# An adaLN block on one core: attention values by half rows beside the other half's logits, the shift transpose one quad later, loops written out, and the feed-forward quantised in one set of 960 columns

## The chip, the cores and the metric

One core of a Trainium2 chip runs the kernel. The metric is the time on the device in microseconds (us) of one execution; lower is better. The engines are named as in the profile: PE (TensorE), PEld (its weight loads), DVE (VectorE), ACT (ScalarE), POOL (GpSimd), SP (SyncE).

## What is computed

The block is a transformer block with adaptive layer norm, for 4 batches of 2048 rows of 256 columns; 16 heads of 16 columns; a feed-forward of 704 columns whose inputs and weights go through blockwise FP4.

```python
def fp4_quant_dequant(x):                       # blocks of 16 along the last dim
    scale = jnp.max(jnp.abs(xb), axis=-1, keepdims=True) / 6.0
    scale = jnp.maximum(scale, jnp.float32(1e-12))
    xn = xb / scale
    idx = jnp.searchsorted(_MID, jnp.abs(xn))
    q = _GRID[idx] * jnp.sign(xn) * scale
def _L0_attn_ref(x, w_in, offsets, amplitudes, sharpness):
    logits = jnp.einsum('bhld,bhmd->bhlm', q, k) * scale + bias[None]
    attn = jax.nn.softmax(logits, axis=-1)
    out = jnp.einsum('bhlm,bhmd->bhld', attn, v)
def _L0_ffn_ref(x, w_gate, w_up, w_down):
    h = jax.nn.silu(fp4_linear(x, w_gate)) * fp4_linear(x, w_up)
    return fp4_linear(h, w_down)
h = _layernorm(x, axis=-1) * (1 + ca) + sa
x = x + ga * _L0_attn_ref(h, ...)
h = _layernorm(x, axis=-1) * (1 + cb) + sb
return x + gb * _L0_ffn_ref(h, ...)
```

`bias` depends only on the head and on the difference of the two positions (a Toeplitz matrix).

## The kernel before, in words

The program has three stages: a set-up (modulation, tables, projections q, k, v into DRAM), attention, and the feed-forward.

**Attention** runs 16 heads x 4 batches x 4 chunks of 512 queries: 256 steps. A step makes 16 key tiles (128 keys each) of transposed logits: keys on the partitions, the chunk's 512 queries along the columns. The softmax needs a shift per query that is at least near the row's maximum. It is found two steps ahead (`LEAD`): PE computes untransposed logits (`max_item`, line 769) into two slots of `p_max`, DVE adds the bias and takes maxima (`row_half`, line 983; `merge`, 992), POOL makes the shift rows (`row_shift`, 1057 to 1065). PE transposes them into a bank of `p_log` (`shift_rows`, 806), ACT copies the 8 rows out (`copy_shift`, 939, tile `shiftT`), and SP writes them by four DMAs into the stacked query rows `q_st` (`store_shift`, 722), so that a later product subtracts them. PE begins a step only when these DMAs of its chunk have landed (the wait on `s_shrow` in `pair`).

On PE a step is four *quads* of four key tiles, written out by hand in `step` (815). A quad has two halves. A half makes two tiles, one in each half of the array's rows (`r` 0 or 1): `log_products` (780) for both, then `log_bias` (789) for both, four matmuls of 32 columns each, side by side. Then comes one item of the maxima, `max_item`. After the two halves of a quad come the values: `values` (799) multiplies the exponentials of four tiles in fp32, `probs`, with `v_st`, as four tiles of 128 rows x 32 columns side by side, into `p_acc`. They lag by two quads: quads 2 and 3 do tiles 0 to 7 of their own step, quads 0 and 1 of the next step do tiles 8 to 15 (`late`). After quad 1 two more entries follow: `out_rows` (812) transposes the finished sums `accT` of the step before last, and `shift_rows` transposes the next step's shifts.

```python
POS_OUT, POS_SHIFT = 2 * QUAD, 2 * QUAD + 1
last = nc.tensor.matmul(p_acc[g * VW:(g + 1) * VW, :], v_st[:, u, kt, :], probs[:, kt, :],
                        start=(j == 0), stop=(j == NQ - 1), tile_position=(0, g * VW))
```

Logit tiles and these two entries take turns in three banks of `p_log` (`take_bank`, 757). ACT reads the tiles in order, `exp_tile` (921), 16 a step; after the eighth it copies `p_acc` (`copy_acc`, 926), then the transposed output (`copy_out`, 932), then the shifts. A quad's first exponential waits until PE has read the old `probs` (`s_pv`), and the first value group of a step, in quad 2, waits until `p_acc` is copied (`s_acc`). DVE's reciprocal (997) and POOL's sums and `finish` (1072 to 1087) add the result to `X`. POOL also loads the next head's tables (`load_tables`, 695 and 697) in four steps of a head. The order of each engine's work is written by hand. Most steps run in hardware loops (`Fori`) of one pair of batches (8 steps) or one head, and their waits compare semaphores with registers.

**Feed-forward.** 64 tiles of 128 rows go through a software pipeline (`turn` on each engine, lines 1224 to 1343). Per tile: ACT normalises (1229), POOL modulates (1263, 1266), DVE quantises the 256 columns of tile t+2 and the 704 hidden columns of tile t in two interleaved sets of nine operations (`quantise`, 118 to 156, tiles `a_...` and `b_...`), PE transposes and multiplies (1320, 1328, 1335, 1343), ACT takes the sigmoid linear unit and copies `up`, POOL multiplies them (`hh`, 1271), and POOL applies the gain and adds the residual.

## Time and profile before

| what | value |
|---|---|
| median of 3 runs | 5067.43 us (5065.45 to 5081.51) |
| the profiled execution's own time | 5066.95 us |
| its span in the trace | 5065.2 us |
| set-up, up to about | 471 us |
| attention, 256 steps | 471 to 4310 us |
| set-up of the feed-forward | 4310 to 4347 us |
| feed-forward, 64 tiles | 4347 to 5065 us |

The profiled execution stands for the others: its time is 0.5 us from their median. Busy times of PE add up records that overlap where matmuls lie side by side in the array, so its share can be full while its work isn't. In rows of groups the columns are line, engine, operation, tiles out and in with their shapes and the count, then busy us and mean ns of one, then the idle time before them and what ended it. A row of a timeline has start in us, length in us, engine, line, operation, tiles and count, and in brackets the idle time before it and what ended that; SPq is SP's queue of DMA issues, PEq PE's own sequencer. A row of windows has the window and its length in us, busy us (and instructions) of PE, PEld, DVE, ACT and POOL in this order, then the granted clock of PE as a share of the full one, the mean share of the DMA engines, and GB/s.

### The profile page before, as it was taken

The numbers are of one execution on the slowest core, as the hardware profiler recorded it, in microseconds if no ns is written. First come the engines' busy times: TensorE is split into PE (matmuls) and PEld (weight loads), VectorE is DVE, ScalarE is ACT, GpSimd is POOL, SyncE is SP. The second block draws the span as 40 slices with busy tenths as digits, with TensorE's granted clock in tenths as the row PEclk, the third lists the DMA queues.
The fourth block names the chain that finished last, engine by engine and source line by source line (L and its number), as shares of the span: only waits on it lengthen the run. The fifth ranks groups of instructions, "written<-read, shape, count | busy, mean of one in ns | idle before, by whom it ended". The sixth has DMA issues, their size and how long they took to land. (4 is left out here: it accounts for less than half of the span.)

```text
span 5065.2 us, 174119 instructions
## 1 busy us (share of the span) xinstructions
PE 4137.7 (82%) x61952; PEld 1685.3 (33%) x61952; DVE 3418.0 (67%) x6184; ACT 2881.8 (57%) x5540; POOL 1023.9 (20%) x2509
## 2 busy tenths in 40 slices
PE   2495788888888888888888888888888888588888
PEld 1362222222222222222222322232222222355555
DVE  7435566666666666666666766676666665789888
ACT  1253566666666666666666666666666666233332
POOL 0001111111111111111111111111111111355554
PEclk6697999999999999999999999999999999799999
DMA  2243101010111111110101010111111100000000
GB/s 88 89 160 95 41 17 42 18 45 22 40 25 36 30 30 36 24 43 22 43 18 42 17 42 18 41 28 39 24 35 30 30 17 10 35 11 12 11 12 14
DMA packets 235834, 180.99 MB, mean 36 GB/s; under 512 B 164705, under 2 KB 217825, under 8 KB 232673
## 3 DMA queue, kind: packets, MB, share of 16 engines
q1 hardware_dynamic: 226418, 118.78, 8.8%
q0 software_dynamic: 6144, 49.16, 4.2%
q8 instruction: 529, 8.67, 0.7%
q10 hardware_dynamic: 2544, 2.76, 0.2%
q14 instruction: 199, 1.63, 0.1%
HBM read 124.92 MB, written 44.64 MB: 33 GB/s over the span
## 5 line engine op out<-in xcount | busy, mean ns | idle before, releaser
L983 DVE CUSTOM_DVE_ANT_0 half_out<-p_max,sum_tab 128x1024 bf16<-128x1024 f32 x2048 | 2501.2, 1224 | 1302.3 <-PE p_max L769 1265.4
L921 ACT ACTIVATE probs<-p_log 128x512 f32<-128x512 f32 x4096 | 2224.7, 595 | 1210.8 <-PE p_log L789 1095.8
L780 PE MATMUL p_log<-q_st,k_st 50*32 50x512 f16 x16384 | 1359.6, 391 | 505.6 <-PEq L757 437.3
L789 PE MATMUL p_log<-bias_tab,pick 64*32 64x512 f16 x16384 | 1129.2, 389 | 23.7 <-issue 22.3
L769 PE MATMUL p_max<-k_st,q_st 48*32 48x512 f16 x16384 | 1085.1, 388 | 73.7 <-DMA k_st<-k_scr 35.1
L799 PE MATMUL p_acc<-probs,v_st 128*32 128x512 f32 x8192 | 1128.7, 620 | 3.8 <-issue 3.3
L780 PEld LDWEIGHTS p_log<-q_st,k_st 50*32 50x32 f16 x16384 | 408.5, 90 | 1776.9 <-issue 1680.9
L1057 POOL TENSOR_SCALAR neg_max<-row_max 128x4 f32<-128x4 f32 x256 | 56.0, 219 | 2142.3 <-DVE row_max L992 2142.3
L769 PEld LDWEIGHTS p_max<-k_st,q_st 48*32 48x32 f16 x16384 | 339.5, 93 | 264.0 <-issue 141.2
L1320 PE MATMUL p_gu<-wguT,xqT 128*128 128x352 f32 x1024 | 347.1, 496 | 3.4 <-ACT xqT L1243 3.4
L799 PEld LDWEIGHTS p_acc<-probs,v_st 128*32 128x32 f32 x8192 | 164.8, 108 | 418.1 <-issue 418.1
L789 PEld LDWEIGHTS p_log<-bias_tab,pick 64*32 64x32 f16 x16384 | 243.7, 89 | 57.2 <-issue 51.9
L1320 PEld LDWEIGHTS p_gu<-wguT,xqT 128*128 128x128 f32 x1024 | 206.9, 208 | 119.3 <-issue 31.4
L1080 POOL TENSOR_TENSOR o_n<-o_sum,den 128x64 f32<-128x64 f32 x256 | 75.0, 293 | 632.4 <-DVE den L997 632.4
L926 ACT COPY accT<-p_acc 128x512 f32<-128x512 f32 x256 | 149.9, 586 | 90.9 <-PE p_acc L799 90.6
L1234 ACT COPY up<-p_gu 128x704 f32<-128x704 f32 x64 | 47.7, 746 | 258.6 <-PE p_gu L1320 258.6
L1328 PE MATMUL p_dn<-wdT,hqT 128*128 128x256 f32 (+1 forms) x768 | 190.5, 390 | 1.9 <-ACT hqT L1250 1.9
L812 PEld LDWEIGHTS p_log<-ident,accT 128*128 128x128 f32 x1024 | 107.9, 141 | 216.6 <-issue 216.3
L1271 POOL TENSOR_TENSOR hh<-gs,up 128x704 f32<-128x704 f32 x64 | 135.8, 2122 | 200.4 <-ACT gs L1235 186.4
L983 DVE DVE_READ_ACCUMULATOR2_ANT half_max<- 128x1 f32 x2048 | 170.4, 83 | 0.0
L812 PE MATMUL p_log<-ident,accT 128*128 128x128 f32 x1024 | 169.2, 288 | 0.1
L1328 PEld LDWEIGHTS p_dn<-wdT,hqT 128*128 128x128 f32 (+1 forms) x768 | 141.5, 191 | 50.4 <-issue 21.2
(142 smaller groups left out, 3028.8 us busy)
## 6 DMA issues: line engine op xcount, KB each, us to landing
sum_tab<-g_sum_scr POOLq DMA_DIRECT2D x64, 496.0 KB, 4.9
q_st<-q_scr SPq DMA_DIRECT2D x384, 64.0 KB, 2.1
k_st<-k_scr SPq DMA_DIRECT2D x384, 64.0 KB, 2.1
q_st<-shiftT SPq DMA_DIRECT2D x1024, 1.0 KB
bias_tab<-g_scr POOLq DMA_DIRECT2D x64, 254.0 KB, 5.3
q_scr<-part SPq DMA_DIRECT2D x32, 384.0 KB, 2.4
k_scr<-part SPq DMA_DIRECT2D x32, 384.0 KB, 2.7
X<-in_L_attn_x SPq DMA_DIRECT2D x16, 512.0 KB, 9.0
```

The source lines that it names most:

```text
L769: last = nc.tensor.matmul(p_max[g * COLS:(g + 1) * COLS, slot, r * CH:(r + 1) * CH], q_st[r * ROWS:r * ROWS + STACK, u, at + g * COLS:at + ...
L780: nc.tensor.matmul(p_log[g * COLS:(g + 1) * COLS, bank_of(POS_LOG[kt]), :], k_st[r * ROWS:r * ROWS + rows, u, at:at + COLS], q_st[r * ROWS ...
L789: last = nc.tensor.matmul(p_log[g * COLS:(g + 1) * COLS, bank_of(POS_LOG[kt]), :], pick[r * ROWS:(r + 1) * ROWS, :], bias_tab[r * ROWS:(r ...
L799: last = nc.tensor.matmul(p_acc[g * VW:(g + 1) * VW, :], v_st[:, u, kt, :], probs[:, kt, :], start=(j == 0), stop=(j == NQ - 1), tile_posi ...
L812: last = nc.tensor.transpose(p_log[:, bank, t * P:(t + 1) * P], accT[:, pr, t * P:(t + 1) * P], ident[:])
L921: nc.scalar.activation(probs[:, kt, :], p_log[:, bank_of(POS_LOG[kt]), :], ACT.Exp).then_inc(s_bank, 1)
L926: nc.scalar.copy(accT[:, pr, :], p_acc[:, :]).then_inc(s_acc, 1)
L983: nc.vector.tensor_tensor_reduce(out=half_out[:, hf, :], in0=p_max[:, hf, :], in1=sum_tab[:, hs, at:at + HW], scale=1.0, scalar=-3.0e38, o ...
L1080: nc.gpsimd.tensor_tensor(o_n[:], o_sum[:, :, 0:HD], den[:].unsqueeze(2).broadcast_to((P, TPC, HD)), ALU.mult).then_inc(s_norm, 1)
L1271: nc.gpsimd.tensor_tensor(hh[:, v, :].rearrange("p (a c) -> p a c", a=2), gs[:, v], up[:, v], ALU.mult).then_inc(s_hh, 1)
L1320: last = nc.tensor.matmul(p_gu[:, k, 0:HALF], xqT[:, v, f, :], wguT[:, f, k * HALF:(k + 1) * HALF], start=(f == 0), stop=(f == FC - 1))
L1328: last = nc.tensor.matmul(p_dn[:, 0:D], hqT[0:rows, v, k, :], wdT[0:rows, k, :], start=(k == 0), stop=(k == FT - 1))
```

## The change

Attention on PE. `values` takes a row half `r`: a value group is now four tiles of 64 rows x 32 columns, and a quad has two groups, one in each half. The group of half r stands between the products and the bias of a logit tile, and both logit tiles of that half of the quad are made in the other row half, one after the other. Each value group waits until the one before it is done (`s_pv`). The wait for `s_acc` moves with the first group of quad 2 to a place between the products and the bias of tile 8. The output transposes stay after quad 1; the shift transpose and its copy on ACT move to the end of quad 2 (`POS_SHIFT`). All loops over heads and pairs of batches are written out on all engines, so waits compare with constants.

Feed-forward. DVE quantises 960 columns at once (256 of tile t+3, 704 of tile t) by nine operations that depend on each other, one set instead of two. DVE also does the modulation, the product of the two hidden halves (from PSUM) and the residual (from PSUM). POOL has no work in the loop: the gain goes into the down weights `wdg` before it, by eight POOL products. All eight transposes of a turn go to one PSUM tile, and ACT copies it in two operations. There are 67 turns.

```diff
-        POS_OUT, POS_SHIFT = 2 * QUAD, 2 * QUAD + 1
+        POS_OUT, POS_SHIFT = 2 * QUAD, 3 * QUAD + 1
         ENTRIES = NT + 2
-        POS_LOG = [kt if kt < POS_OUT else kt + 2 for kt in range(NT)]
+        POS_LOG = [kt + (kt >= 2 * QUAD) + (kt >= 3 * QUAD) for kt in range(NT)]
...
-                    with sp.Fori(1, H - 1) as h:
+                    for h in range(1, H - 1):
                         head(h, False, False)
...
-                    def values(u, j):
-
+                    def values(r, u, j, before):
+
+                        if before is not None:
+                            pe.wait_ge(s_pv, ready(before))
+                            pe.sem_inc(s_pturn, 1)
                         for g in range(QUAD):
                             kt = j * QUAD + g
-                            last = nc.tensor.matmul(p_acc[g * VW:(g + 1) * VW, :], v_st[:, u, kt, :], probs[:, kt, :],
-                                                    start=(j == 0), stop=(j == NQ - 1), tile_position=(0, g * VW))
+                            last = nc.tensor.matmul(p_acc[g * VW:(g + 1) * VW, :], v_st[r * ROWS:(r + 1) * ROWS, u, kt, :],
+                                                    probs[r * ROWS:(r + 1) * ROWS, kt, :],
+                                                    start=(j == 0 and r == 0), stop=(j == NQ - 1 and r == 1),
+                                                    tile_position=(r * ROWS, g * VW))
                         last.then_inc(s_pv, 1)
...
                             for half in range(2):
+                                with_values, with_log = half, 1 - half
...
-                                    log_products(x, u, c, kt)
-                                for x in range(2):
-                                    log_bias(x, hs, c, j * QUAD + 2 * half + x)
+                                    log_products(with_log, u, c, kt)
+                                    if x == 0:
+                                        if not late:
+                                            if j == 2 and half == 0:
...
+                                                pe.wait_ge(s_acc, free1(i))
+                                                pe.sem_inc(s_pturn, 1)
+                                            n = 2 * (j - 2) + half
+                                            values(with_values, u, j - 2, 2 * NQ * i + n - 1 if n else None)
+                                        elif not begins:
+                                            values(with_values, pu, j + 2, 2 * NQ * (i - 1) + 2 * (j + 2) + half - 1)
+                                    log_bias(with_log, hs, c, kt)
...
                             if j == 1:
                                 take_bank()
                                 if not (known and i < LEAD):
                                     out_rows(c % 2, bank_of(POS_OUT))
+                            if j == 2:
                                 take_bank()
                                 if follows:
                                     shift_rows(i + 1, (c + 1) % 2, bank_of(POS_SHIFT))
...
                                     exp_tile(i, kt)
-                                    if kt == POS_OUT - 1:
+                                    if kt == 2 * QUAD - 1:
...
+                                    if kt == 3 * QUAD - 1:
                                         if not (known and i == STEPS - 1):
                                             copy_shift(i + 1, entry(i, POS_SHIFT), (c + 1) % 2, bank_of(POS_SHIFT),
...
+                    for b in range(B):
+                        gain = mod_row[:, GB, b, :].unsqueeze(1).broadcast_to((P, full, D))
+                        nc.gpsimd.tensor_tensor(wdg[:, b, 0:full, :], wdT[:, 0:full, :], gain, ALU.mult)
...
+                            nc.vector.tensor_tensor(src[:, D:], gs[:], p_gu[:, FF:FW], ALU.mult).then_inc(s_hh, 1)
...
+                        nc.vector.tensor_tensor(res[:, v, :], p_dn[:, 0:D], row(X[:, bass.ds(t, 1), :]), ALU.add).then_inc(s_res, 1)
...
+                        dve.wait_ge(s_step, n * QOPS + 7)
+                        nc.vector.tensor_tensor(xn[:], xn[:], big[:], ALU.add).then_inc(s_step, 1)
+                        dve.wait_ge(s_step, n * QOPS + 8)
+                        nc.vector.tensor_tensor(xn[:], xn[:], big[:], ALU.subtract).then_inc(s_step, 1)
```

On PE, the second half of a quad stood like this before, with the value group of all rows behind the maxima; a name in brackets is the semaphore that the instruction waits for:

```order
L780 MATMUL p_log<-q_st,k_st 32x512 [waits s_bank]
L780 MATMUL p_log<-q_st,k_st 32x512 x3
L780 MATMUL p_log<-q_st,k_st 32x512 [waits s_bank]
L780 MATMUL p_log<-q_st,k_st 32x512 x3
L789 MATMUL p_log<-bias_tab,pick 32x512 x8
L769 MATMUL p_max<-k_st,q_st 32x512 [waits s_slot]
L769 MATMUL p_max<-k_st,q_st 32x512 x7
L799 MATMUL p_acc<-probs,v_st 32x512 x4
```

And now, in quad 2 (its first half waits for `s_acc` at the place of `s_pv`):

```order
L780 MATMUL p_log<-q_st,k_st 32x512 [waits s_oc]
L780 MATMUL p_log<-q_st,k_st 32x512 x3
L802 MATMUL p_acc<-probs,v_st 32x512 [waits s_pv]
L802 MATMUL p_acc<-probs,v_st 32x512 x3
L789 MATMUL p_log<-bias_tab,pick 32x512 x4
L780 MATMUL p_log<-q_st,k_st 32x512 [waits s_bank]
L780 MATMUL p_log<-q_st,k_st 32x512 x3
L789 MATMUL p_log<-bias_tab,pick 32x512 x4
L769 MATMUL p_max<-k_st,q_st 32x512 [waits s_slot]
L769 MATMUL p_max<-k_st,q_st 32x512 x7
L811 MATMUL p_log<-ident_h,shift 8x128 [waits s_bank,s_sh]
```

The values (now line 802) moved from behind the maxima to between the products and the bias of a tile, with a wait of their own, and the shift transpose (now 811) closes this quad.

On ACT the middle of a step, from the last exponential of quad 1 to the first of quad 2, was this, with register instructions (ISA) ahead of each operation:

```order
L921 ACTIVATE probs<-p_log 128x512 [waits s_log]
L925 ISA
L926 COPY accT<-p_acc 128x512 [waits s_pv]
L930 ISA
L931 ISA [waits s_log]
L932 COPY o_raw<-p_log 128x272 [waits s_osum]
L937 ISA
L938 ISA [waits s_log]
L939 COPY shiftT<-p_log 8x128 [waits s_shrow1]
L949 ISA
L920 ISA [waits s_pv]
L921 ACTIVATE probs<-p_log 128x512 [waits s_log]
```

It is now:

```order
L921 ACTIVATE probs<-p_log 128x512 [waits s_log] x3
L926 COPY accT<-p_acc 128x512 [waits s_pv]
L932 COPY o_raw<-p_log 128x272 [waits s_osum,s_log]
L921 ACTIVATE probs<-p_log 128x512 [waits s_log,s_pv]
L921 ACTIVATE probs<-p_log 128x512 [waits s_log] x3
L939 COPY shiftT<-p_log 8x128 [waits s_shrow1,s_log]
L921 ACTIVATE probs<-p_log 128x512 [waits s_log,s_pv]
```

Four exponentials now stand between the output copy and the shift copy, and the register instructions are gone.

On DVE a turn of the feed-forward was a pair of sets; its first eight rows (the rest goes on in pairs to line 156):

```order
L132 TENSOR_REDUCE a_max<-h 128x16 [waits s_hh,s_ht,s_xq,s_hq,s_xt,s_h2]
L132 TENSOR_REDUCE b_max<-hh 128x44
L135 TENSOR_SCALAR a_max<-a_max 128x16 [waits s_adv]
L135 TENSOR_SCALAR b_max<-b_max 128x44 [waits s_bdv]
L138 RECIPROCAL a_inv<-a_max 128x16 [waits s_adv]
L138 RECIPROCAL b_inv<-b_max 128x44 [waits s_bdv]
L141 TENSOR_TENSOR a_xn<-h,a_inv 128x256 [waits s_adv]
L141 TENSOR_TENSOR b_xn<-hh,b_inv 128x704 [waits s_bdv]
```

The whole turn is now:

```order
L1233 TENSOR_TENSOR h<-h,mod_row 128x256 [waits s_h0]
L1237 TENSOR_TENSOR src<-gs,p_gu 128x704 [waits s_gs]
L1240 TENSOR_TENSOR src<-h,mod_row 128x256 [waits s_mod]
L1226 TENSOR_TENSOR res<-p_dn,X 128x256 [waits s_out0,s_dn]
L1249 TENSOR_REDUCE top<-src 128x60 [waits s_hh,s_step]
L1251 TENSOR_SCALAR top<-top 128x60 [waits s_step]
L1253 RECIPROCAL inv<-top 128x60 [waits s_step]
L1255 TENSOR_TENSOR xn<-src,inv 128x960 [waits s_step]
L1257 TENSOR_SCALAR big<-xn 128x960 [waits s_step]
L1260 TENSOR_SCALAR big<-big 128x960 [waits s_step]
L1262 TENSOR_TENSOR xn<-xn,big 128x960 [waits s_step]
L1264 TENSOR_TENSOR xn<-xn,big 128x960 [waits s_step]
L1268 TENSOR_TENSOR qd<-xn,top 128x960 [waits s_t,s_step]
```

Four products of other engines came to DVE, and each of the wide operations waits for the one before it.

## Rows read from the trace of the kernel before

**Rows 1.** The page: span, busy time of each engine, and one group of part 5.

```profile
span 5065.2 us, 174119 instructions
...
PE 4137.7 (82%) x61952; PEld 1685.3 (33%) x61952; DVE 3418.0 (67%) x6184; ACT 2881.8 (57%) x5540; POOL 1023.9 (20%) x2509
...
L799 PE MATMUL p_acc<-probs,v_st 128*32 128x512 f32 x8192 | 1128.7, 620 | 3.8 <-issue 3.3
```

**Rows 2.** Busy time by window: attention, feed-forward.

```profile
471.00:4310.00 3839.00, 3269.34 (x58495) 1106.82 (x58495) 2524.95 (x4574) 2509.88 (x4863) 644.37 (x2162) 0.97 0.13 30
...
4347.00:5065.00 718.00, 608.53 (x2304) 408.21 (x2304) 626.71 (x1152) 224.03 (x447) 364.41 (x319) 0.93 0.04 12
```

**Rows 3.** PE's timeline in one step.

```profile
3002.86 0.41 PE L780 MATMUL p_log<-q_st,k_st 50*32 50x512 f16 x8
3003.08 0.40 PE L789 MATMUL p_log<-bias_tab,pick 64*32 64x512 f16 x8
...
3004.26 0.40 PE L780 MATMUL p_log<-q_st,k_st 50*32 50x512 f16 x4 [0.36 <-PEq L757]
...
3005.03 1.07 PE L799 MATMUL p_acc<-probs,v_st 128*32 128x512 f32 x8
3006.02 0.41 PE L780 MATMUL p_log<-q_st,k_st 50*32 50x512 f16 x8
...
3012.36 0.66 PE L812 MATMUL p_log<-ident,accT 128*128 128x128 f32 x4
...
3013.09 0.40 PE L780 MATMUL p_log<-q_st,k_st 50*32 50x512 f16 x4
```

**Rows 4.** ACT's timeline of the same step and the next one's first copy.

```profile
3003.52 2.30 ACT L921 ACTIVATE probs<-p_log 128x512 f32<-128x512 f32 x4 [0.86 <-PE p_log L789]
...
3012.49 0.58 ACT L926 COPY accT<-p_acc 128x512 f32<-128x512 f32 x1 [0.33 <-PE p_acc L799]
...
3013.13 0.39 ACT L932 COPY o_raw<-p_log 128x272 f32<-128x272 f32 x1
3013.41 0.25 ACT L939 COPY shiftT<-p_log 8x128 f16<-8x128 f16 x1
...
3026.74 0.59 ACT L926 COPY accT<-p_acc 128x512 f32<-128x512 f32 x1 [0.33 <-PE p_acc L799]
```

**Rows 5.** Timeline of the first step; SP's issues in a later one.

```profile
467.54 0.25 ACT L939 COPY shiftT<-p_log 8x128 f16<-8x128 f16 x1 [52.58 <-PE p_log L806]
...
467.82 2.60 SPq L722 DMA_DIRECT2D q_st<-shiftT  x4
...
471.72 0.92 PE L780 MATMUL p_log<-q_st,k_st 50*32 50x512 f16 x8 [4.22 <-PEq L757]
...
2999.91 2.44 SPq L722 DMA_DIRECT2D q_st<-shiftT  x4
```

**Rows 6.** PE's timeline at a disturbed step; the window behind it.

```profile
2513.39 0.40 PE L780 MATMUL p_log<-q_st,k_st 50*32 50x512 f16 x4 [2.92 <-PEq L757]
...
2515.00:2521.70 6.70, 6.00 (x72) 1.40 (x66) 2.79 (x6) 2.42 (x5) 0.60 (x3) 0.50 0.22 62
```

**Rows 7.** Groups by line of DVE and POOL: feed-forward, and two of the set-up.

```profile
L153 DVE TENSOR_TENSOR b_xn<-b_xn,b_tmp 128x704 f32<-128x704 f32 x64 | 78.7, 1230 | 0.1
L150 DVE TENSOR_TENSOR b_xn<-b_xn,b_tmp 128x704 f32<-128x704 f32 x64 | 56.3, 879 | 0.1
L144 DVE TENSOR_SCALAR b_tmp<-b_xn 128x704 int32<-128x704 int32 x64 | 33.0, 516 | 0.1
L138 DVE RECIPROCAL b_inv<-b_max 128x44 f32<-128x44 f32 x64 | 25.1, 392 | 0.1
...
L141 DVE TENSOR_TENSOR f_xn<-f_raw,f_inv 128x4480 f32<-128x4480 f32 x1 | 4.8, 4826 | 0.0
...
L475 DVE SCALAR_TENSOR_TENSOR rest<-pqk,part 128x512 f32<-128x512 f32 x64 | 44.3, 691 | 121.7 <-ACT part L553 121.7
...
L1271 POOL TENSOR_TENSOR hh<-gs,up 128x704 f32<-128x704 f32 x64 | 135.8, 2122 | 200.4 <-ACT gs L1235 186.4 <-DVE hq L156 14.0
```

More of the change, by code:

```diff
@@ L873, in pair @@
                                 i = n * NC + c
-                                more = not (kind == "last" and i >= STEPS - LEAD)
+                                more = i < STEPS - LEAD
                                 pe.wait_ge(s_shrow[c % 2], 16 * SHIFT_DMAS * (n * (NC // 2) + c // 2 + 2))
@@ L910, in _ @@
                     for j in range(2, NQ):
-                        values(1, j)
+                        for r in range(2):
+                            values(r, 1, j, 2 * NQ * (STEPS - 1) + 2 * j + r - 1)
                     out_rows((STEPS - 2) % 2, bank_of(ENTRIES))
@@ L963, in _ @@
                     copy_shift(0, 0, 0, bank_of(-1), 0)
-                    pair(0, "first")
-                    with act.Fori(1, N // 2 - 1) as np_:
-                        pair(np_, "middle")
-                    pair(N // 2 - 1, "last")
+                    for np_ in range(N // 2):
+                        pair(np_)
                     copy_acc(STEPS - 1, (STEPS - 1) % 2)
@@ L1020, in pair @@
                                     dve.wait_ge(s_tab, TAB_COUNT * (np_ // HP + 2))
-                                step(i, c, ms, not (kind == "last" and i >= STEPS - LEAD))
+                                step(i, c, ms, i < STEPS - LEAD)
                     dve.sem_inc(s_row, START)
@@ L1210, in tiles @@
             def tiles(eng, body):
-                for t in range(-3, 2):
+                for t in range(-LAG, 2):
                     body(t, t % 2, lambda k, t=t: 0 <= t + k < T)
@@ L1217, in tiles @@
                         body(t2 * 2 + u, u, lambda k: True)
-                for t in range(T - 4, T + 1):
+                for t in range(T - 4, T):
                     body(t, t % 2, lambda k, t=t: 0 <= t + k < T)
@@ L1252, in _ @@
-                    for s in (s_h0, s_gs, s_xqT, s_hqT, s_fo):
+                        if not (isinstance(t, int) and t < 2):
+                            act.wait_ge(s_dn, ready(t - 2))
+                        nc.scalar.copy(qT[:, u, 0:TAIL_AT], p_t[:, u, 0:TAIL_AT])
+                        nc.scalar.copy(qT[0:FTAIL, u, TAIL_AT:], p_t[0:FTAIL, u, TAIL_AT:]).then_inc(s_tc, 1)
+                        if has(2):
+                            act.wait_ge(s_gu, ready(t + 2))
+                            nc.scalar.activation(gs[:], p_gu[:, 0:FF], ACT.Silu).then_inc(s_gs, 1)
@@ L1313, in turn @@
                     def turn(t, u, has):
-                        v = 1 - u
-                        if has(1):
-                            pe.wait_ge(s_xqT, ready(t + 1))
-                            pe.wait_ge(s_gs, free1(t + 1))
-                            for k in range(4):
+                        n = t + LAG
+                        pe.wait_ge(s_q, n + 1)
+                        if not (isinstance(n, int) and n < 2):
+                            pe.wait_ge(s_tc, n - 1)
+                        for k in range(FC + FT):
+                            rows = min(P, QW - k * P)
+                            last = nc.tensor.transpose(p_t[0:rows, u, k * P:(k + 1) * P], qd[:, u, k * P:k * P + rows], ident[:])
@@ L1319, in turn @@
+                        last.then_inc(s_t, 1)
+                        if has(2):
+                            pe.wait_ge(s_tc, n)
+                            pe.wait_ge(s_hh, free1(t + 2))
+                            for at in range(0, FW, CH):
+                                end = min(FW, at + CH)
                                 for f in range(FC):
-                                    last = nc.tensor.matmul(p_gu[:, k, 0:HALF], xqT[:, v, f, :], wguT[:, f, k * HALF:(k + 1) * HALF],
+                                    last = nc.tensor.matmul(p_gu[:, at:end], qT[:, 1 - u, f * P:(f + 1) * P], wguT[:, f, at:end],
@@ L1351, in _ @@
                 def _(sp):
+                    for v in range(2):
+                        sp.sem_inc(s_out[v], 16)
                     with sp.Fori(0, B) as b:
```

309 lines of the change are left out of this document (118 added, 191 removed).

## The prediction

> **What bounds the kernel now.** I read the page's first part and then busy time by stage [rows 1, 2]. Two stages carry nearly all of the 5065 us: attention, 3839 us for its 256 steps (15.0 us each), and the feed-forward, 718 us for its 64 tiles. In attention no engine is full. Per step DVE is busy 9.9 us (2525 / 256) and ACT 9.8 us, and PE, whose records overlap, 12.8 us. So the limit is a chain between engines, and it is read from one quad on PE's timeline [rows 3]. From the products at 3002.86 to the next quad's at 3006.02 it takes 3.16 us; at 3004.26 PE waits 0.36 us for a bank of `p_log`, and the value group holds the array from 3005.03 to 3006.02. ACT answers with four exponentials in 2.30 us and then sits idle 0.86 us, because PE makes no logits while it does values [rows 4]. Four quads make 12.7 us; the two transposes add 0.73 us (3012.36 to 3013.09) and some waits, and copy to copy an undisturbed step is 14.25 us (3012.49 to 3026.74) [rows 3, 4]. The other 0.75 us of the mean are disturbed steps. In the worst of them PE stands still 2.92 us before its step, and then runs 6.7 us at a granted clock of 0.50 (1.2 GHz) [rows 6].
>
> The feed-forward is DVE's: 627 of 718 us busy, and its operations are slower than they need be. `b_xn` takes 1230 ns on line 153 and 879 ns on line 150 for the same shape; line 153 is the one that runs beside POOL's `hh` product [rows 7].
>
> **Attention, the quad.** A value group becomes two, each with the 64 rows of one half of the array, and the other half makes two logit tiles meanwhile. Consecutive fp16 groups start 0.22 us apart (3002.86, 3003.08) [rows 3], so two tiles (products, bias, products, bias) in one half-array take 0.88 us. The value group took 0.99 us with all rows; columns and passes stay, so I give 0.99 us to each of the new ones. Half a quad is then 0.99 us with the logits covered, plus 0.22 us of maximum products: 1.2 us, a quad 2.4 us instead of 3.16. The new wait of each value group for the one before (a matmul of it takes 0.62 us [rows 1], its second pass starts about 0.44 us after the first, since the group takes 1.07 us in all [rows 3], and 0.1 us for the semaphore) just fits in those 1.2 us. What it costs if the two halves don't overlap is a rival below.
>
> The trace never shows fp32 and fp16 matmuls side by side. The lower bound of half a quad is what DVE and ACT allow (two exponentials, 1.15 us); the upper bound is no overlap, 0.99 + 5 x 0.22 = 2.1 us. I take 1.2, near the lower end, because fp16 groups on the two halves do run together in rows 3: eight matmuls of two tiles in 0.41 us.
>
> **Attention, the chain that comes to decide.** The shift transpose moves from the end of the second quad to the end of the third. Its result must go PE, ACT (`shiftT`), SP (four DMAs), `q_st`, and only then may PE begin the next step. The prologue shows that trip with nothing over it: the copy starts at 467.54 and lasts 0.25 us, SP issues for 2.60 us, and PE's first products start at 471.72, 3.93 us after the copy's end [rows 5]. Inside the stage the four issues take 2.44 us [rows 5], so I use 3.8 us. Before, two quads (6.3 us) covered it. Now one quad of 2.4 us is left, and it isn't covered. The step, from its first products: first exponential at 0.66 (3002.86 to 3003.52); eight at 0.575 us to 5.3; `accT` copy 0.58, done at 5.9. The first value group of the third quad waits for that copy, and this wait now stands between the products and the bias of tile 8, where it stood behind four tiles before. So bias 8 is late next: about 0.15 us to PE and 0.5 us through the bias to ACT give exponential 8 at 6.55, and `o_raw` (0.39 us) goes into that gap. Exponentials 8 and 9 end at 7.7; tiles 10 and 11 come half a quad later, so the twelfth ends at 8.95. `shiftT` 0.25: 9.2. Trip 3.8: **13.0 us**. PE is through with the fourth quad at about 10.9 and waits 2.1 us.
>
> SP's row loads and POOL's table loads go on as before; the tables are now issued some 1.5 us before the shift instead of after it, so they collide with it less. Written-out loops take register work and the jump back out of PE's, ACT's, DVE's and POOL's streams; the idle of rows 6 stands at such a jump. I keep 0.3 of the 0.75 us for disturbed steps, since PE now idles 2.1 us in each and some of them will lose clock. That gives 13.3 us x 256 = 3405 us, **434 us less**. Bounds: ACT alone with the trip (12 x 0.575 + 0.66 + 0.58 + 0.39 + 0.25 + 3.8 = 12.6 us) saves 614 us; the upper ends are the rivals.
>
> **Feed-forward.** 18 operations become nine of 960 columns, all dependent, and four of POOL's and ACT's go to DVE. From 704 columns I go up by 1.045 ns a column ((4826 - 879) / (4480 - 704)): 0.88 becomes 1.15 us, the double-rate 0.52 becomes 0.65 [rows 7]. Five of the first kind (reduction, two scalings by block, add, subtract: 5.75), two of the second (1.3), a reciprocal of 60 columns (0.5, from 0.39 for 44) and the small scaling before it (0.2): 7.75 us. Added: the product from PSUM, 704 columns, 0.89 (0.69 for 512 plus 192 more columns), and three of 256 columns, 0.43 each (0.69 less 256 columns): 2.2 us [rows 7]. With 0.03 us between dependent ones a turn is 10.3 us, against 718 / 64 = 11.2 now. There are 67 turns (the first three of 9 us) and 8 us of tail: 27 + 64 x 10.3 + 8 = 694 us. PE's 608 us of busy time [rows 2] are 9.5 us a tile, under 10.3: covered, by 0.8 us only. The gain table needs eight products on POOL before the loop (four of 1280 columns, at 3 ns a column of `hh`, and four small ones: 19 us), in the 37 us between the two stages; most of them lie beside other work of these 37 us, and I put 4 us there. **20 us less**, between 45 less and, if PE's clock falls, 40 more.
>
> **Sum.** The profiled run took 5066.95 us (span 5065.2 and 1.75 around it; the median is 5067.43): 5066.95 - 434 - 20 = **4613 us**.
>
> **Rivals.**
> *Program order on PE.* Half a quad could take 1.31 us: tile 0's bias stands behind the second pass of the value group, and if PE starts matmuls strictly in program order it waits 0.44 us for it, so 0.44 + 3 x 0.22 + 0.22. The step is then set by PE up to the twelfth tile (5.2 for two quads, 0.7 for the transpose, the wait for `accT` to 6.75, 3.4 to the copy's end at 10.4, trip 3.8): 14.2, with disturbed steps 14.35 us, and the time 5067 - 166 - 20 = 4880 us. For it: nothing in rows 3 starts out of order. Against it: the four column groups of a value group overlap although each has two passes. The Trainium skill ("TensorE: Matmul & The Clock Gate", The mechanism) states the rule: matmuls start and end in program order, and only weight loads are pulled ahead. No run here has yet shown it for fp32 beside fp16.
> *No overlap, slower.* If PE drains between the fp32 group in one half and the fp16 groups in the other, half a quad is 2.1 us, PE needs 8 x 2.1 + 1.2 = 18 us a step, and the kernel takes 5067 + 256 x 3.0 - 20 = 5815 us. It turns slower where half a quad passes 1.7 us. For it: every change of tile shape in rows 3 costs about 0.1 us, and whether a change of type does is not seen.
> *The clock falls, slower.* PE idles 2.1 us in each step; after 2.92 us it lost 6.7 us to half clock [rows 6]. If that came in every step, 3.4 us of work would be added: 16.4 us, 5067 + 358 - 20 = 5405 us. Slower from a loss of 2.0 us a step. Against it: 2.1 is less than 2.92, and much less than a whole stretch stands idle.
> *The trip is shorter than in the prologue*, and ACT alone sets 12.6 us: 4430 us.
> *Nothing changes:* the late shift eats all that the overlap gives, 15.0 us.
>
> **How the numbers follow.** Forecast 0.46; program order 0.24; shorter trip 0.08; no overlap 0.12; clock 0.06; nothing 0.04. About 0.3% (15 us) is what a measurement of this kernel can tell from no change. Faster 0.78, same 0.04, slower 0.18. The range 4420 to 5080 takes in the first three and no change, with up to 0.75 us a step on either forecast; the slower rivals, 0.18, stay outside. The faster cases' own range is 4420 to 4920.
>
> **What would show it.** Right: a wait of about 2 us of PE on the bank line before each step, with `shiftT` ending 3.8 us earlier; quads of 2.4 us; exponentials of one quad without the 0.86 us gap; bias 8 behind `accT`; DVE turns of 10.3 us without the 1230 ns rows. Wrong: a bias that starts with the second value pass (program order), value records that never overlap fp16 ones (no overlap), a granted clock under 0.9 in attention (clock), or PE working up to the step's end (the trip is hidden, and my sum has the wrong bound).

## The result and the profile after

The change took 5490.43 us (median of 4 runs, 5482.61 to 5501.43) beside 5066.44 us for the kernel before on the same chip (4 runs): a ratio of 1.083, 95% interval 1.080 to 1.086. The forecast was 4613 us; the measured time lies above its range of 4420 to 5080. The page's span and engines [rows 1], and the windows of the three stages (columns as in rows 2):

```profile
span 5480.8 us, 173565 instructions
...
PE 4309.9 (79%) x69912; PEld 2099.1 (38%) x69912; DVE 3431.5 (63%) x5892; ACT 2769.8 (51%) x5354; POOL 669.4 (12%) x2197
```

```profile
471.00:4774.00 4303.00, 3472.64 (x66687) 1586.73 (x66687) 2528.78 (x4574) 2468.94 (x4863) 640.99 (x2162) 0.95 0.12 27
4774.00:4811.00 37.00, 0.00 (x0) 0.00 (x0) 28.14 (x73) 1.79 (x3) 14.18 (x8) 0.50 0.30 101
4811.00:5480.80 669.80, 576.12 (x2072) 341.27 (x2072) 634.54 (x859) 153.84 (x263) 0.00 (x0) 0.97 0.04 13
```

The feed-forward fell from 718 to 670 us [rows 2], the stretch between the stages stayed at 37 us, and attention rose from 3839 to 4303 us, 16.8 us a step. All of the loss is there. The clock (0.95 in attention, 0.97 before [rows 2]) can be no more than a small part of it: 2% of 4303 us are an estimated 90 us, if PE set all of the time. PE's timeline of the change, around 3005 us:

```profile
3005.17 0.40 PE L780 MATMUL p_log<-q_st,k_st 50*32 50x512 f16 x4 [0.88 <-PEq L757]
3005.32 0.63 PE L802 MATMUL p_acc<-probs,v_st 64*32 64x512 f32 x4
3005.39 0.40 PE L789 MATMUL p_log<-bias_tab,pick 64*32 64x512 f16 x4
3005.61 0.40 PE L780 MATMUL p_log<-q_st,k_st 50*32 50x512 f16 x4
3005.75 0.63 PE L802 MATMUL p_acc<-probs,v_st 64*32 64x512 f32 x4
3005.82 0.40 PE L789 MATMUL p_log<-bias_tab,pick 64*32 64x512 f16 x4
3006.04 0.56 PE L769 MATMUL p_max<-k_st,q_st 48*32 48x512 f16 x8
3006.40 0.42 PE L780 MATMUL p_log<-q_st,k_st 50*32 50x512 f16 x4
3006.55 0.63 PE L802 MATMUL p_acc<-probs,v_st 64*32 64x512 f32 x4
...
3013.19 0.63 PE L802 MATMUL p_acc<-probs,v_st 64*32 64x512 f32 x4 [0.39 <-ACT accT L926]
3013.22 0.40 PE L789 MATMUL p_log<-bias_tab,pick 64*32 64x512 f16 x4
...
3015.60 0.39 PE L769 MATMUL p_max<-k_st,q_st 48*32 48x512 f16 x2
3017.00 0.40 PE L769 MATMUL p_max<-k_st,q_st 48*32 48x512 f16 x6 [1.01 <-issue]
...
3021.83 0.40 PE L780 MATMUL p_log<-q_st,k_st 50*32 50x512 f16 x4 [1.51 <-PEq L757]
```

Values and logits do run side by side: the bias (3005.39) starts 0.07 us after the value group's first pass and before its second (3005.75; an fp32 matmul leaves two records here, one for each pass), and this half quad takes 1.23 us (3005.17 to 3006.40). But eight maximum products of one group are torn apart by 1.01 us with the word "issue" (3015.60, 3017.00): PE waited for no engine. The DMA view of that place shows what was going on; here are the queues of 3014.2 to 3014.4 us:

```profile
DMA packets 1, 0.02 MB, mean 82 GB/s; under 512 B 0, under 2 KB 0, under 8 KB 0
...
q8 instruction: 1, 0.02, 39.2%
```

One packet of instructions (16384 bytes) starts at 3014.3, and PE goes on 2.7 us later. For each of these transfers in the trace I took PE's longest gap between the starts of two of its instructions, in the 4 to 4.5 us behind the transfer's start. Between 500 and 4740 us there are 551 transfers; 521 have a gap over 0.7 us, the median gap is 1.40 us, and the gap ends 2.41 us after the transfer's start (half of them within 2.27 to 2.57). Between two transfers lie some 257 instructions of PE. Before, 139 of 517 had such a gap. The view of waits of PE, summed over the run, of the change:

```profile
PE p_log L780 <- PEq L757: 248.3, 370, 4.2
...
PE p_max L769 <- issue: 123.4, 113, 3.9
PE p_log L780 <- issue: 115.5, 95, 4.1
PE p_acc L802 <- issue: 107.9, 120, 3.8
PE p_log L789 <- issue: 99.3, 105, 3.3
PE p_acc L802 <- ACT accT L926: 77.4, 167, 0.6
```

The four "issue" lines make 446 us. The same four of the kernel before make 69 us:

```profile
PE p_log L780 <- PEq L757: 437.3, 981, 4.9
...
PE p_max L769 <- issue: 27.9, 34, 1.5
...
PE p_log L789 <- issue: 22.3, 33, 3.6
...
PE p_log L780 <- issue: 15.3, 22, 3.3
...
PE p_acc L799 <- issue: 3.3, 3, 2.1
```

So PE stands still 377 us more without a cause in another engine, and only 189 us less at the waits ahead of the logits (437.3 and 248.3 us, line 757: the bank and, at a step's start, the shift rows).

In the feed-forward, DVE's groups by line are close to the forecast [rows 7], and the slow neighbour of POOL is gone:

```profile
L1255 DVE TENSOR_TENSOR xn<-src,inv 128x960 f32<-128x960 f32 x67 | 77.6, 1159 | 2.3
L1264 DVE TENSOR_TENSOR xn<-xn,big 128x960 f32<-128x960 f32 x67 | 77.6, 1157 | 2.3
L1237 DVE TENSOR_TENSOR src<-gs,p_gu 128x704 f32<-128x704 f32 x64 | 56.3, 880 | 0.0
L1260 DVE TENSOR_SCALAR big<-big 128x960 f32<-128x960 f32 x67 | 44.3, 660 | 2.3
L1253 DVE RECIPROCAL inv<-top 128x60 f32<-128x60 f32 x67 | 35.4, 528 | 2.3
```

### The profile page after: what moved, and what is told of

The parts are those of the page before. It is cut to its first block and busy times, and to the rows that moved or that the text cites. A ratio compares the mean times of both kernels' runs of the same rounds, so it can differ in the third digit from the quotient of the medians.

```text
span 5480.8 us, 173565 instructions
## 1 busy us (share of the span) xinstructions
PE 4309.9 (79%) x69912; PEld 2099.1 (38%) x69912; DVE 3431.5 (63%) x5892; ACT 2769.8 (51%) x5354; POOL 669.4 (12%) x2197
## 5 line engine op out<-in xcount | busy, mean ns | idle before, releaser
L802 PE MATMUL p_acc<-probs,v_st 64*32 64x512 f32 x16384 | 2410.7, 633 | 190.0 <-issue 107.9
L780 PE MATMUL p_log<-q_st,k_st 50*32 50x512 f16 x16384 | 1792.0, 400 | 385.9 <-PEq L757 248.3
L789 PE MATMUL p_log<-bias_tab,pick 64*32 64x512 f16 x16384 | 1788.6, 397 | 99.9 <-issue 99.3
L769 PE MATMUL p_max<-k_st,q_st 48*32 48x512 f16 x16384 | 1303.5, 397 | 174.1 <-issue 123.4
L802 PEld LDWEIGHTS p_acc<-probs,v_st 64*32 64x32 f32 x16384 | 409.1, 107 | 539.7 <-issue 512.4
L789 PEld LDWEIGHTS p_log<-bias_tab,pick 64*32 64x32 f16 x16384 | 467.8, 94 | 214.0 <-issue 197.9
L1294 PE MATMUL p_gu<-wguT,qT 128*128 128x512 f32 (+1 forms) x768 | 321.2, 568 | 0.3
L1294 PEld LDWEIGHTS p_gu<-wguT,qT 128*128 128x128 f32 x768 | 141.6, 191 | 155.0 <-issue 124.6
L1303 PE MATMUL p_dn<-wdg,qT 128*128 (+3 forms) x768 | 192.8, 393 | 2.3 <-ACT qT L1204 2.3
L1303 PEld LDWEIGHTS p_dn<-wdg,qT 128*128 128x128 f32 (+1 forms) x768 | 142.7, 192 | 55.4 <-issue 21.8
```

The source lines that it names most:

```text
L769: last = nc.tensor.matmul(p_max[g * COLS:(g + 1) * COLS, slot, r * CH:(r + 1) * CH], q_st[r * ROWS:r * ROWS + STACK, u, at + g * COLS:at + ...
L780: nc.tensor.matmul(p_log[g * COLS:(g + 1) * COLS, bank_of(POS_LOG[kt]), :], k_st[r * ROWS:r * ROWS + rows, u, at:at + COLS], q_st[r * ROWS ...
L789: last = nc.tensor.matmul(p_log[g * COLS:(g + 1) * COLS, bank_of(POS_LOG[kt]), :], pick[r * ROWS:(r + 1) * ROWS, :], bias_tab[r * ROWS:(r ...
L1294: last = nc.tensor.matmul(p_gu[:, at:end], qT[:, 1 - u, f * P:(f + 1) * P], wguT[:, f, at:end], start=(f == 0), stop=(f == FC - 1))
L1303: last = nc.tensor.matmul(p_dn[:, 0:D], qT[0:rows, u, D + k * P:D + (k + 1) * P], gain, start=(k == 0), stop=(k == FT - 1))
```

## The experiments

Theory F: the written-out PE stream runs dry at each transfer of instructions. Rivals: the late shift's trip (T), the value tiles themselves (V). Ratios are to the kernel before, run beside each group of runs. Its median was 5066 to 5098 us from group to group, so a difference between runs of two groups is good to some 30 us, and small ones are better read from the ratios.

### Loops and shift apart: e1 to e4

PE's loops put back (e1), written out in the kernel before (e2), the shift transpose back behind quad 1 (e3), both put back in the change (e4):

```diff
-                    for np_ in range(HP * H):
-                        pair(np_, np_ // HP % 2)
+                    pairs(1, HP, 0)
+                    with pe.Fori(HP, HP * (H - 1), 2 * HP) as of_head:
...
-        POS_OUT, POS_SHIFT = 2 * QUAD, 3 * QUAD + 1
+        POS_OUT, POS_SHIFT = 2 * QUAD, 2 * QUAD + 1
```

> The change with only PE's loops over heads and pairs put back (the loops of before, the other engines stay written out). In the trace of the change PE stands still for a median of 1.4 us, 2.4 us after the start of each 16384-byte instruction transfer of its queue, at 521 of 551 such transfers in attention; before, only at 139 of 517. Theory F (instruction fetch): the written-out PE stream runs dry at each of these borders, and loops keep it a transfer ahead; then most of the stalls go, a step of 16.74 us falls to 13.7 to 14.4 us and the time to 4720 to 4900 us. Rival V (the new values): the stalls come from the denser stream of 64x32 value tiles, so loops change nothing: 5440 to 5540 us. Rival T (the trip): the late shift transpose alone costs the time: 5440 to 5540 us as well.

> The kernel before with only PE's loops written out. Theory F: PE stalls 1.2 to 1.4 us at each of some 2 transfers a step, of which a part falls into waits that were there anyway (0.6 us): 0.8 to 1.3 us a transfer, a step of 16.5 to 17.5 us, 5450 to 5700 us. Rival V: nothing changes, 5050 to 5080 us, or 40 us less without the stops at the loop ends.

> The change as it is (written out) with the shift transpose and its copy back behind the second quad. Theory F with the trip beside it: PE is then never kept waiting by the shift rows and is full: 4 quads of 2.6 us, 0.9 us of transposes, 2.2 stalls of 1.4 us, 14.3 us a step and 4860 us (4800 to 5050). Rival T: the trip is all of the loss, and the step comes to the 12 us that PE's work takes, about 4270 us. If the trip costs nothing: 5490 us.

> Both: PE's loops back and the shift transpose behind the second quad; the 64x32 values and the new feed-forward stay. Theory F with the trip: 4 quads of 2.5 to 2.6 us and 0.9 us of transposes, 11.3 to 12.3 us a step with some disturbed ones, 4090 to 4350 us. Rival V (the new values make the stalls): 14.3 us a step, about 4860 us.

| run | us | ratio (95%) |
|---|---|---|
| e1, loops back | 5292.82 | 1.041 (1.039 to 1.043) |
| e2, before written out | 5147.32 | 1.013 (1.011 to 1.015) |
| e3, early shift | 5298.44 | 1.042 (1.040 to 1.045) |
| e4, both | 5035.47 | 0.991 (0.989 to 0.993) |

All four missed their numbers, and each cause has a part. Writing PE out costs 263 us (e3 less e4), the late shift 192 us (the change less e3; 207 by the ratios) to 257 us (e1 less e4). But with both gone the change only equals the kernel before: no theory of the first round covers what the overlap should have given. In the kernel before writing out costs only 65 us (e2); its PE waits more for banks anyway (the 437.3 us above), which may hide the stops, but that was not tried.

### The feed-forward alone, half of the waits, longer loops, the late shift alone: e5 to e8, e10

```diff
-                                with_values, with_log = half, 1 - half
+                                with_values = half if j % 2 == 0 else 1 - half
+                                with_log = 1 - with_values
...
-                                            values(with_values, u, j - 2, 2 * NQ * i + n - 1 if n else None)
+                                            values(with_values, u, j - 2, 2 * NQ * i + n - 1 if half else None)
```

That is e6. In e7 the body of PE's loop is two heads; e10 is e6 with e7. In e8 the kernel before gets the change's `POS_SHIFT`; e5 is the kernel before with the new feed-forward stage.

> The kernel before with the new feed-forward alone. In the profile of the change the feed-forward from the end of DVE's statistics takes 675 us where it took 724, and the stretch between the two stages 51 us where it took 44.5: if the parts don't meddle with each other, 42 us less than before, 5035 to 5045 us beside a kernel before of 5082 us. If the new stage gained only because attention left something else behind (code, clock), nearer to 5080 us.

> As e4 (PE's loops back, early shift), with the row halves of the value groups in the order 0,1,1,0 instead of 0,1,0,1. Two groups of one half follow each other without a wait, so the wait on the group before stands in four of eight places of a step. Theory W (the wait of a value group on the one before sets the half quad: first pass, second pass 0.43 us later, 0.63 us of it and about 0.25 us to the next start, 1.30 us): 0.1 to 0.25 us less in each of the four, 0.4 to 1.0 us a step, 4780 to 4930 us. Theory F (stalls of instruction transfers alone hold the step at 15.0 us): 5000 to 5050 us.

> As e4, with PE's loop body four times as long (two heads, 32 steps), so 7 jumps back in place of some 35. In e4 PE stands still 3.2 to 3.6 us at a jump. Theory F1 (a taken jump sets the lead of the transfers, and the lead lasts): 25 to 28 stops less, 50 to 100 us, 4930 to 4990 us. Theory F2 (the lead wears off in straight code, and jumps renew it): nearer to e3, which has no loops, 5100 to 5300 us.

> The kernel before with only the shift transpose and its copy moved behind the third quad. Theory T: the twelfth exponential ends about 9.8 us after a step's first products (0.66 us to the first, three quads of 3.16 us less the last gap of 0.86, transposes 0.5), the copy and the trip take 4.5 us, so the next products start at 14.3 to 14.6 us where the undisturbed step takes 14.25 us: 0 to 0.4 us a step, and more in the steps whose shift rows land late behind table loads: 5090 to 5220 us. If the trip only costs where the values are split: 5070 to 5090 us.

> e6 and e7 together: PE's loops of 32 steps, early shift, value groups in the order 0,1,1,0. Each alone gave a ratio to the kernel before of about 0.985, e4 0.991: if the two gains add, 0.978 to 0.982, 4970 to 5000 us; if both fill the same gaps, 0.984.

| run | us | ratio (95%) |
|---|---|---|
| e5, new feed-forward alone | 5053.70 | 0.990 (0.987 to 0.992) |
| e6, half of the waits | 5032.10 | 0.985 (0.982 to 0.988) |
| e7, longer loops | 5022.54 | 0.984 (0.982 to 0.987) |
| e8, late shift alone | 5262.65 | 1.032 (1.029 to 1.034) |
| e10, e6 and e7 | 4953.24 | 0.976 (0.973 to 0.978) |

e5: the feed-forward's gain, 44 us beside 5097.57, stands by itself. Since e4's ratio is 0.991, the split values gave nothing by themselves there. e8: the late shift costs 165 us even in the kernel before, more than the 5090 to 5220 us of T. e6 is only 0.6% better than e4, short of W; the waits between value groups are a small part. e7: F2 falls, and the long stops at jumps back do go (from some 20 of 3.3 to 4.2 us in e4's trace to 6), but the time falls by 0.7%, some 33 us, less than F1 gave. e10: the two gains add.

e7 shows a thing of its own. Its first 16 steps are written out (480 to 715 us of the trace): 30 of 31 transfers stop PE by more than 0.4 us, 44.7 us in all, 1.44 us a transfer. In the first pass of the loop, before any jump back (715 to 1195 us), 53 of 74 do, 48.9 us, 0.66 us a transfer.

### What a loop body has that written-out code lacks: e9, e11, e14

e9 puts two small loops into e3. e11 gives PE eight register waits a step that are always met; `turn` is a register that the program counts to 3. e14 has the same waits on the variable of a loop of one turn, which is always 1 and needs no register instruction: its trace has e11's some 1920 added semaphore instructions, but only e3's 792 fused register operations, where e11 has 2714. This is e11's edit:

```diff
+                                    if x == 0 and i >= 16:
+                                        pe.wait_ge(s_pturn, 2 * pe.snap(turn, min_val=1, max_val=4) + 2 * j + half)
+                                        pe.sem_inc(s_pturn, 1)
                                     log_products(with_log, u, c, kt)
```

> As e3 (the change, written out, early shift), and on PE alone three stretches in one kernel: steps 0 to 15 as in e3; then a loop of two turns around one semaphore instruction (one jump back) and steps 16 to 127 written out; then steps 128 to 255 written out inside a loop of one turn (entered, never jumped back). All waits are on constants. In e7 the stop of PE at a transfer is 1.44 us in the 16 steps written out and 0.66 us from the first loop on, before any jump back. Theory J (entering a loop, or a jump, sets the transfers' lead, and it lasts): 1.4 to 1.5 us up to step 15, and 0.6 to 0.9 us behind one of the two loops, a step of 16.0 us falling to 14.9, and 5050 to 5200 us in all. Theory R (the register instructions ahead of the waits in a loop body make the difference): 1.4 to 1.5 us in all three stretches and 5290 to 5330 us.

> As e3 (the change, written out, early shift), and PE from step 16 on gets eight register instructions a step with a wait that is always met: ahead of each half quad it computes a number between 6 and 13 from a register and waits until a semaphore that is far past it has that value. Nothing else is changed, there are no loops around steps. e9 showed that entering or closing a small loop doesn't change the stops of 1.5 us. Theory R (register instructions ahead of waits, of which the loop bodies have some 13 a step, are what lets the transfers come earlier than PE needs them): in steps 0 to 15 stops of 1.5 us as before, and from step 16 on 0.6 to 1.0 us; 5050 to 5200 us although work was added. Rival N (register instructions only add time; it is the loop bodies themselves): stops of 1.5 us throughout and 5300 to 5420 us.

> The control to e11: e3 with eight always-met waits a step at the same places and the same extra semaphore instruction, but on a constant, so that no register instruction is issued. Theory R (register instructions give the lead): stops of 1.5 us throughout and 5290 to 5350 us. Rival: any added instruction or wait at these places gives it, and the time is that of e11, 4940 to 4960 us.

e9: 5300.64 us, 1.044 (1.042 to 1.047), with median gaps of 1.64, 1.58 and 1.53 us in its three stretches: theory J falls. These gaps, and those of the table below, are found as in the result. e11: 4952.07 us, 0.976 (0.973 to 0.978). In its steps 0 to 15 the median gap is 1.50 us, from step 16 on 0.59 us. Work was added and 346 us went away. e14: 5108.85 us, 1.007 (1.005 to 1.008), 190 us less than e3 (181 by the ratios): these added waits help too, the register waits nearly twice as much, so R is right only in part. The view of waits of e11 shows the issue lines that e3 had at 155.2 and 162.1 us:

```profile
PE p_max L769 <- issue: 51.0, 84, 2.6
...
PE p_log L780 <- issue: 45.2, 70, 3.5
```

What changes is how early the transfer starts: the count of instructions that PE still starts between the transfer's start and the gap. Over 730 to 4100 us, the step as a mean, the others as medians:

| run | step us | longest gap us | started before the gap |
|---|---|---|---|
| e3, none | 16.06 | 1.55 | 33 |
| e14, 8 waits without register work | 15.28 | 1.07 | 53 |
| e11, 8 register waits | 14.61 | 0.59 | 72 |
| e12 (below), 16 register waits | 14.39 | 0.38 | 88 |

In e3, e14 and e11 the gap ends at nearly the same time after the transfer's start, 2.4 to 2.5 us (medians); a stop is shorter where more of PE's work is left to fill that time. Why the transfer starts earlier no run shows; that it does, and that the time follows, the four runs do (e12 also has the order of e6, so not all of its gain is the waits').

### The change without these stops, and the order of bias and values: e12, e13, e15 to e17

e12 is e11 with e6's order and sixteen register waits; e13 is the change (late shift) with e11's eight. e15, e16 and e17 are e11, e12 and e13 with the first bias of a half ahead of the value group:

```diff
                                     log_products(with_log, u, c, kt)
+                                    log_bias(with_log, hs, c, kt)
                                     if x == 0:
...
-                                    log_bias(with_log, hs, c, kt)
                                 if more:
```

> e11 with the value groups in the order 0,1,1,0 (half of their waits, as in e6 and e10) and sixteen always-met register waits a step instead of eight, one ahead of each logit tile. If the stops at transfers shrink with the number of register instructions and the value waits cost 0.1 us each as between e4 and e6: 4780 to 4900 us. If eight register waits already give all the lead there is, or sixteen take as much as they give: 4900 to 4980 us.

> The change as it is (late shift, written out) with the eight always-met register waits a step of e11 from step 16 on, nothing else. It shows what the late shift costs where the transfers hardly stop PE. Theory T with F (both prices stand apart: the written-out stream 263 to 350 us, the late shift 165 us in the kernel before, 192 us in e3, 257 us in e4): e11's 4952 plus 165 to 260, 5115 to 5215 us. If the late shift only cost because the stops stood in its shadow: 4960 to 5050 us. If the register waits don't help here: 5490 us.

> e11 (written out, early shift, eight register waits) with one change of order: in the first tile of a half the bias stands ahead of the value group instead of behind it. In e13's trace a step's first exponential starts 1.39 us after the first products, where it took 0.66 us before, though the bias of the tile has run 0.2 us after the products: it starts 0.18 us after the end of the second pass of the value group that stands ahead of the bias in the program. Theory C (a matmul may overtake one of the other row half, but what it has done is only told to other engines when all ahead of it in the program are done): the first exponential comes at 0.66 to 0.75 us again, the first tile of every half is told 0.6 to 0.7 us earlier, the accT wait holds no bias any more, and a step gets 0.4 to 1.0 us shorter, 4690 to 4850 us. Rival (the first exponential waits for something else, or PE sets the step alone): 4930 to 5000 us.

> e12 (order 0,1,1,0, sixteen register waits) with the bias of the first tile ahead of the value group. Theory C: 0.4 to 0.8 us a step less than e12's 4886, 4680 to 4790 us; the best version so far. Rival: 4870 to 4920 us.

> e13 (the change with its late shift and eight register waits) with the bias of the first tile ahead of the value group: the change with its two hidden prices taken out. The chain of a step is then the one of the forecast: first exponential at 0.7 us instead of 1.39, no bias held by the accT wait (1.38 us from the copy's end to exponential 9 become 0.9 to 1.1), trip 3.8 to 4.0. Theory C: 1.0 to 1.5 us a step less than e13's 5230, 4850 to 4980 us. Rival: 5200 to 5250 us.

| run | us | ratio (95%) |
|---|---|---|
| e12 | 4885.96 | 0.962 (0.961 to 0.964) |
| e13 | 5230.36 | 1.031 (1.029 to 1.033) |
| e15 | 4979.74 | 0.982 (0.980 to 0.984) |
| e16 | 4722.95 | 0.931 (0.929 to 0.934) |
| e17 | 5202.37 | 1.026 (1.025 to 1.028) |

e12 came out as expected; which of its two edits gave how much was not tried. e13: with small stops the late shift costs 278 us against e11, somewhat more than expected; what the excess is was not tried. The order: PE's and ACT's timelines of e13 at a step's start, bias behind the values:

```profile
3005.97 0.40 PE L780 MATMUL p_log<-q_st,k_st 50*32 50x512 f16 x4 [1.26 <-PEq L848]
3006.12 0.63 PE L805 MATMUL p_acc<-probs,v_st 64*32 64x512 f32 x4
3006.18 0.40 PE L789 MATMUL p_log<-bias_tab,pick 64*32 64x512 f16 x4
3006.40 0.40 PE L780 MATMUL p_log<-q_st,k_st 50*32 50x512 f16 x4
3006.55 0.63 PE L805 MATMUL p_acc<-probs,v_st 64*32 64x512 f32 x4
```

```profile
3007.36 1.08 ACT L931 ACTIVATE probs<-p_log 128x512 f32<-128x512 f32 x2 [1.97 <-PE p_log L789]
```

and of e17, bias ahead:

```profile
3011.30 0.40 PE L780 MATMUL p_log<-q_st,k_st 50*32 50x512 f16 x4 [0.41 <-PEq L848]
3011.45 0.63 PE L805 MATMUL p_acc<-probs,v_st 64*32 64x512 f32 x4
3011.52 0.40 PE L789 MATMUL p_log<-bias_tab,pick 64*32 64x512 f16 x4
```

```profile
3012.02 1.24 ACT L931 ACTIVATE probs<-p_log 128x512 f32<-128x512 f32 x2 [0.60 <-PE p_log L789]
```

On the array the two look alike: the bias runs 0.2 us after the products. But ACT starts 1.39 us after the products in e13 (median and lower quartile of all steps 1.39), 0.18 us behind the end of the second value pass (3007.18), and 0.72 us after them in e17 (both 0.72). Theory C holds as far as the records go: a matmul may start before one that is ahead of it, and ACT hears of it only when that one is done. (The ends of matmuls in the records are modelled, so whether the bias itself ends late or only its signal is late can't be told from them.)

The times follow only in e16, by 163 us against e12, as expected; e15 and e17 missed, and came out where the rival had put them. In e15 the half quads without a transfer or transposes get shorter and more even, a median of 1.23 us (half of them within 1.23 to 1.31) in place of 1.35 (1.23 to 1.65) in e11, which is the forecast's 1.2. But the longest gap at a transfer grows from 0.59 to 1.23 us, and the time is 28 us worse. One reading is that PE, no longer held by the values, runs sooner into the next transfer; that was not tried by itself. In e17 the gap grows too, from 0.60 to 1.18 us, and the time falls by only 28 us against e13. In e16, with twice the register waits and the other order, the gap grows too (from 0.38 to 0.78 us), but the gain stays; which of the two lets it stay was not tried. It is the fastest version, 347 us under the kernel before beside it (5070.31).

## Why the prediction was wrong

Times from a step's first products, medians of the traces:

| event | forecast | change | e13 | e17 |
|---|---|---|---|---|
| first exponential starts | 0.66 | 1.39 | 1.39 | 0.72 |
| eighth ends | 5.3 | 7.8 | 7.0 | 7.1 |
| `accT` copied | 5.9 | 8.3 | 7.5 | 7.6 |
| ninth starts | 6.55 | 9.7 | 8.9 | 7.9 |
| `shiftT` copied | 9.2 | 12.7 | 11.3 | 11.2 |
| from there to the next products | 3.8 | 3.8 | 4.0 | 4.0 |
| the step | 13.0 | 16.7 | 15.5 | 15.5 |

- **The chain that decides** was named rightly: PE waits for the shift rows (1.51 us at 3021.83; over all steps a median of 0.63 us, forecast 2.1), the trip takes 3.8 us as forecast, bias 8 stands behind `accT` (3013.19, 3013.22). But `shiftT` is copied 3.5 us later than forecast, and 2.5 us of that are there at the eighth exponential.
- **The step that failed first** is "written-out loops take register work and the jump back out", counted as a gain. The written-out stream costs 263 us (e3 less e4), and 346 us come back by adding eight register waits a step to it (e11; 337 by the ratios). What PE's instructions need in transfers was no term of the sum, though the trace of before has them in its DMA queues. The Trainium skill ("Runtime: NRT & Kernel Launch", Instruction fetch mechanics) says that crossing a 16 KiB border is mostly hidden. In the change it isn't: PE stands still there for a median of 1.40 us.
- **"First exponential at 0.66"** and the 1.2 us of half a quad: the overlap on the array is as forecast (1.23 us at 3005.17, 0.07 us from values to bias), but ACT hears of the logits 0.7 us later (e13 against e17). So the forecast and the rival of program order are both half right: here matmuls don't start in program order, but another engine hears of them in program order. The Trainium skill ("TensorE: Matmul & The Clock Gate", The mechanism) gives program order for starts and ends alike. The order in which ACT hears of them agrees with that; the starts in the records don't (bias at 3005.39, second value pass at 3005.75).
- **The wait of a value group for the one before** was to fit just in 1.2 us. It does: the next group starts 1.23 us after the one before (3005.32, 3006.55), and taking half of these waits away gave only 0.6% (e6 against e4).
- **The gain of the overlap** did not come. Attention was to fall by 434 us; with loops and the early shift (e4, ratio 0.991) the split values gave nothing beyond the new feed-forward (e5, 0.990). That some of it can be had, e16 shows (0.931), with the bias first, half of the value waits and sixteen register waits; how much of e4's missing gain each of these holds is not shown.
- **The late shift** was priced only as part of a chain that would end sooner than the step before. By itself it costs 165 us in the kernel before (e8), and 192 to 278 us with the split values.
- **Feed-forward:** 48 us less where 20 were forecast. A turn takes 9.8 us on average, not 10.3. The wide operations came out as priced (1.16 and 0.66 us; 1.15 and 0.65), and so did the sum of a turn's operations (9.96 us; 9.95 forecast). What was mis-sized is the time between them: the dependent ones stand some 0.03 us apart as priced, but each of the five others starts 0.08 to 0.09 us before the record of the one before it ends.
- **Rivals:** the clock stayed at 0.95, values and logits overlap, so both slower rivals were wrong as mechanisms. The largest loss, the stops at transfers of instructions, was in none of them; the second, the late shift, stood only in the one that expected no change.

Put together, against the kernel before: feed-forward about -45 us, split values about 0, written-out loops +263, late shift +192; the sum is 410, and 424 were measured. That these agree proves little: the last two are steps of one row of runs (e4, e3, the change), so the sum has to come near. The feed-forward (e5) and, in the kernel before, the late shift (e8) and writing out (e2) were also measured apart.

## What to carry to other kernels

Count the instructions as a resource: where a change makes an engine's stream denser or writes loops out, look in the trace at what the engine does 1 to 3 us after each transfer of instructions. Two matmuls that overlap on the array are not yet told in that order, so put what another engine waits for ahead of a long neighbour. When a faster piece moves the time little, look for the same time elsewhere: in e15 the gaps at the transfers grew as the half quads shrank, and the same edit paid only on top of e12's order and waits (e16).

## What was not expected of the hardware

Eight waits a step that are always met, on register values, made a kernel 346 us faster (e3 to e11), the same without register work 190 us (e14). The transfer of 16384 bytes of instructions starts 33 PE instructions ahead of the gap without them, 72 with the register waits. ACT heard of a bias 0.7 us later because a matmul that ran beside it stood ahead of it in the program (e13 against e17).
